# Filling the attention score stacks by transfers inside SBUF instead of through DRAM

## The chip, the cores and the metric

The program runs on the 8 cores of one Trainium2 chip. Each core computes a quarter (256 tokens) of one of two sequences and writes it out; there is no traffic between cores. The metric is the time in microseconds (us) of the slowest core.

## The reference

Four layers in a row on activations of shape [2, 1024, 128]: a state-space layer, a top-1 mixture of experts, an attention layer, and a top-2 mixture of experts. The change is in the attention layer, whose core is

```
qk = x @ w_attn.T + b_attn ; q, k = split(qk)
q, k, v = heads(q), heads(k), heads(x)       # 16 heads of 8 columns
scores = einsum('bhqd,bhkd->bhqk', q, k) / sqrt(8)
```

followed by a causal softmax, the product with v, and a second term built from the differences between the shifted values (v of the next token) and the attention output, with a key activation of its own. x is the layer-normed input. The result goes through a projection.

## The kernel before, in words

Everything of a core's sequence (1024 tokens) is kept in SBUF; each layer is a block in which the five engines run their own instruction lists and wait on semaphores.

**The score stacks.** The scores must be exact to about float32 though they are computed with bfloat16 matmuls. So q and k (each [128 columns, 1024 tokens], columns on partitions) are cut into three bfloat16 parts (`parts`), and for each head the products of six pairs of parts are stacked along the contraction dimension: `TERMS`, six terms of 8 rows, plus two shift rows at row 32, which make 50 rows (`STACK_ROWS`). The stacks `qst` and `kst` have 128 partitions: a head with an even number within its group (jp = 0) stands in partitions 0 to 49, an odd one (jp = 1) in 64 to 113. The 16 heads form 4 groups (g) of 4. Since a head's 8 rows of q and k come from other partitions than the stack wants, the parts move by DMA.

**How they are moved.** `spill` (L1140 to L1146) writes, for each of the 12 entries of `SPILLS` (operand a, part, term m), the rows of some heads to a DRAM tensor `scratch` ordered by head and row. `fill` (L1148 to L1153) reads them back for one group with four DMAs, one per operand and jp. The queue of SyncE (SP) runs: the shift rows to scratch (L1174), the spill of group 0 for the first 512 tokens, a wait, its fill, a wait for the fill of group 0's second half, the spill of the other 12 heads (12 DMAs), the two DMAs of `v_next` (L1184, L1185), a wait, the 12 fills of groups 1 to 3, and the two weight loads of the last layer (L1190). ScalarE's queue (ACT) spills and fills group 0's second 512 tokens, ahead of its share of the softmax. `v_next` is `xl` (the normed input, tokens on partitions) moved by one token: the large DMA takes partitions 1 to 127 to 0 to 126, the small one carries the last row over.

**What uses them.** A unit is one group and one half (512 tokens) of the queries: unit 0 is group 0's first half, unit 1 its second, then groups 1 (second half first), 2 and 3. TensorE (PE) computes scores for the row maxima (`maximum`, L1470, matmul L1483 and the masks' L1487), VectorE (DVE) reduces them (L1373), the maxima go back into the stack as shift rows; then PE computes transposed scores (`scores_transposed`, L1530), ACT takes the exponential (L1315), GpSimd (POOL) zeroes what lies above the diagonal (L1255), and PE multiplies by the values (`values`, L1544). PE's order over all of this is a list written by a planner (`softmax_order`), which assumes that all stacks are there. Eight `ma_scores` (L1554, copied by ACT at L1321, masked by POOL at L1235) of the second term are interleaved with the maxima of unit 1. POOL waits for `v_next` (`pool.wait_ge(s_vnext, 32)`) ahead of its first diagonal at L1255. The first maximum of each unit waits for the group's fill:

```
pe.wait_ge(s_filled[g + 1 if u else 0], FILL)
```

Of the kernel before, what the change touches and what calls it, by code (L numbers as in the profile page):

```python
# [13 lines left out]
BF16 = mybir.dt.bfloat16  # L14
# [4 lines left out]
P = 128  # L19
D = 128  # L20

L = 1024
TOK = L
# [1011 lines left out]
def attention(nc, ctx, ps, c, ins, w, s_w, loaded, x_sb, x_own, own, before, scratch, area, late, stacks, s_stacks):  # L1035
# [11 lines left out]
    def sb(n, shape, dt=F32):  # L1047
        return ctx.enter_context(nc.sbuf_tensor(f"att_{n}", shape, dt))
# [35 lines left out]
    wT = sb("wT", [P, 4, P])  # L1084
# [10 lines left out]
    s_scratch, s_filled = [sem(f"spilled_{i}") for i in range(3)], [sem(f"stacks_filled_{i}") for i in range(GROUPS + 1)]  # L1095
# [14 lines left out]
    FILL = 16 * 4  # L1110
# [29 lines left out]
    def spill(queue, heads, cols, n, spilled):  # L1140

        h = slice(heads[0], heads[-1] + 1)
        for a, part, m in SPILLS:
            made = ((s_whole, 2 * n + a + 1), (s_middle, 2 * n + a + 1), (s_parts[a], n + 1))[part]
            queue.wait_ge(*made)
            queue.dma_start(scratch[a, h, term_at(m):term_at(m) + HD, cols], parts[h.start * HD:h.stop * HD, a, part, cols]).then_inc(spilled, 16)  # L1146

    def fill(queue, g, cols, filled):  # L1148

        for jp in range(2):  # L1150
            rows = slice(HEAD_AT * jp, HEAD_AT * jp + STACK_ROWS)
            for a, stack in ((0, qst[rows, g, jp::2, cols]), (1, kst[rows, g, :, cols])):
                queue.dma_start(stack, scratch[a, g * GH + jp:(g + 1) * GH:2, :, cols].rearrange("h r t -> r h t")).then_inc(filled, 16)  # L1153
# [5 lines left out]
    def shift_rows(u, jp):  # L1159

        g, half = UNITS_OF[u]
        rows = slice(HEAD_AT * jp + TOP_AT, HEAD_AT * jp + TOP_AT + TOP_PARTS)
        return qst[rows, g, jp::2, half * CH:(half + 1) * CH], turn_bank.bitcast(BF16)[rows, :].rearrange("p (h t) -> p h t", h=PAIRS)
# [4 lines left out]
    @block.sync  # L1168
    def _(sp):
        def spill_shift_rows(heads):  # L1170

            h = slice(heads[0], heads[-1] + 1)
            for a, stack in ((0, qst[:, 0, 0, :]), (1, kst[:, 0, 0, :])):
                sp.dma_start(scratch[a, h, TOP_AT:TOP_AT + TOP_PARTS, :], stack[0:TOP_PARTS * len(heads), :]).then_inc(s_scratch[0], 16)  # L1174
# [88 lines left out]
    def _(act):  # L1263
# [5 lines left out]
        nc.scalar.activation(flat(wT[:, :, :]), bank[0], ACT.Copy).then_inc(s_wT_sb, 1)  # L1269
        for n in range(NCH):  # L1270
            act.wait_ge(s_xT, n + 1)
            nc.scalar.activation(xT[:, n * CH:(n + 1) * CH], bank[4 + n], ACT.Copy).then_inc(s_xT_sb, 1)
        for n in range(NCH):
            cols = slice(n * CH, (n + 1) * CH)
            for a, name in enumerate(("q", "k")):
                act.wait_ge(s_proj, 2 * n + a + 1)
                nc.scalar.activation(parts[:, a, 0, cols], bank[PROJ_BANKS[name] + n], ACT.Identity,
                                     bias=w["b_attn"][:, a:a + 1]).then_inc(s_whole, 1)
# [57 lines left out]
    def _(dve):  # L1336
        step = Steps(dve, s_step)
        last = Steps(dve, s_last)
        layer_norm_on_vector(nc, dve, step, NCH, NT, x_sb, xl, raw, stats, s_variance, s_deviation, s_xn)
# [3 lines left out]
        nc.vector.memset(v_next[96:, NT - 1, :], 0.0).then_inc(s_init, 1)  # L1343
# [5 lines left out]
        for n in range(NCH):  # L1349
            cols = slice(n * CH, (n + 1) * CH)  # L1350
            for a, name in enumerate(("q", "k")):
                dve.wait_ge(s_whole, 2 * n + a + 1)
                nc.vector.scalar_tensor_tensor(rest[:, a, cols], bank[PROJ_BANKS[name] + n], w["b_attn"][:, a:a + 1], parts[:, a, 0, cols],
                                               ALU.add, ALU.subtract).then_inc(s_rest, 1)
# [83 lines left out]
    def _(pe):  # L1438
# [10 lines left out]
        pe.wait_ge(s_wT_sb, 1)  # L1449
        for n in range(NCH):  # L1450
            pe.wait_ge(s_xT_sb, n + 1)
            for a, name in enumerate(("q", "k")):
                nc.tensor.matmul(bank[PROJ_BANKS[name] + n], wT[:, a, :], xT[:, n * CH:(n + 1) * CH], start=True, stop=True).then_inc(s_proj, 1)
# [16 lines left out]
        def maximum(i):  # L1470
# [4 lines left out]
            pe.wait_ge(s_filled[g + 1 if u else 0], FILL)  # L1475
# [4 lines left out]
            for h in range(heads):  # L1480
                j = first + 2 * h
                rows = head_rows(j)
                t = nc.tensor.matmul(out[:, h, :], qst[rows, g, j, qt * P:(qt + 1) * P], kst[rows, g, j // 2, k0:k0 + n], start=True, stop=not diagonal)  # L1483
# [35 lines left out]
        def scores_transposed(k):  # L1519
# [7 lines left out]
            if k >= T_BANKS:  # L1527
# [3 lines left out]
                             qst[rows, g, j, half * CH + lo:(half + 1) * CH], start=True, stop=True).then_inc(s_t, 1)  # L1531
# [144 lines left out]

def attention_loads(g):
# [8 lines left out]
def build(nc, ins, out):  # L1686

    ctx = ExitStack()
    with ctx:
# [15 lines left out]
        scratch = nc.dram_tensor("stack_rows", [2, HEADS, STACK_ROWS, TOK], BF16, kind="Internal").ap()  # L1705
# [3 lines left out]
        att_w = {name: sb(f"att_w_{name}", shape) for name, shape, _ in att_src}  # L1709
        s_att_w = sem("attention_weights")  # L1710
# [13 lines left out]
        early += [(att_w[name][...], src, s_att_w) for name, _, src in att_src]  # L1724
        early += [(top2_w[name][...], src, s_top2_w) for name, _, src in top2_src if name not in ("w1", "w2")]
# [5 lines left out]
        stacks = sb("q_stack", [P, GROUPS, GH, L], BF16), sb("k_stack", [P, GROUPS, PAIRS, L], BF16)  # L1731
# [4 lines left out]
        with ExitStack() as stage:  # L1736
            attention(nc, stage, ps, c, of("L1_attn_"), att_w, s_att_w, 16 * len(att_src), x_sb, x_own, own, before, scratch, area, late, stacks, s_stacks)
# [41 lines left out]
```

## Time and profile before

| | |
|---|---|
| median of 3 runs | 498.56 us (498.4 to 499.2) |
| the profiled execution | 502.99 us, slowest core (core 5) span 501.5 us |
| spans of the eight cores | 491.5 to 501.5 us |
| PE busy | 424.4 us (85% of the span) |
| DVE / ACT / POOL busy | 255.2 / 236.0 / 155.6 us |

How to read it: the attention layer begins at about 237 us of the profiled span and its softmax ends at about 450 us. A timeline row gives the start and the length of one or several merged instructions; in brackets stands how long the engine was idle ahead of it and what released it. PEclk is the TensorE clock that was granted, 1.0 being 2.4 GHz and 0.5 being 1.2 GHz. The DMA share is the mean over 16 DMA engines, so that one engine that is always busy shows as 0.06.

### The profile page before, as it was taken

What the parts mean: (1) busy time and instruction counts of PE and PEld (TensorE: products, weight loads), DVE (VectorE), ACT (ScalarE), POOL (GpSimd) and SP (SyncE); (2) the same over time, 40 slices, a digit from 0 to 9 for tenths busy, and PEclk for the clock granted to TensorE, in tenths of its full rate; (3) what the DMA queues carried; (4) which work ended last, traced back from release to release, by engine and by line L of the source; (5) the groups of instructions that cost most, each with busy time, mean ns of one, the idle gap of its engine ahead of it and who ended that gap; (6) DMA issues with size and microseconds to landing.
All of it is one profiled execution on the core that took longest, in us unless ns stands there. A gap on an engine that the chain in (4) does not pass through costs nothing. (4 is left out here: it accounts for less than half of the span.)

```text
span 501.5 us, 9239 instructions; the slowest of 8 cores (491.5 to 501.5 us)
## 1 busy us (share of the span) xinstructions
PE 424.4 (85%) x2476; PEld 247.9 (49%) x2476; DVE 255.2 (51%) x526; ACT 236.0 (47%) x492; POOL 155.6 (31%) x166
## 2 busy tenths in 40 slices
PE   3999698999999974998629933999999999797787
PEld 3443476767676742576324410434443434274666
DVE  5100277676667634247646740667577867200234
ACT  2243486766556303563530330575675556841161
POOL 1600037677556740013560201411052301141000
PEclk9999789999999996999765765686677679977669
DMA  6402012213212100000022435500000000000000
GB/s 132 71 1 65 25 42 65 81 68 84 66 48 81 63 0 0 2 1 1 20 75 90 153 94 145 161 2 3 1 2 2 1 1 3 1 1 1 0 1 12
DMA packets 21642, 20.88 MB, mean 42 GB/s; under 512 B 7090, under 2 KB 14411, under 8 KB 21594
## 3 DMA queue, kind: packets, MB, share of 16 engines
q1 hardware_dynamic: 19488, 19.46, 13.8%
q10 hardware_dynamic: 2106, 0.83, 0.6%
q8 instruction: 24, 0.39, 0.3%
q14 instruction: 24, 0.20, 0.1%
HBM read 16.29 MB, written 3.47 MB: 39 GB/s over the span
## 5 line engine op out<-in xcount | busy, mean ns | idle before, releaser
L1373 DVE TENSOR_REDUCE att_top<-ps 128x1 f32<-128x512 f32 (+3 forms) x160 | 92.8, 631 | 55.0 <-PE ps L1483 31.6
L1315 ACT ACTIVATE att_pT<-ps 128x512 f32<-128x512 f32 (+3 forms) x192 | 81.2, 496 | 65.6 <-PE ps L1530 64.8
L255 POOL TENSOR_TENSOR ssm_hc<-ssm_h,ssm_c_rows 128x1024 f32<-128x1024 f32 x32 | 75.3, 2355 | 58.2 <-DVE ssm_h L411 31.6
L562 PEld LDWEIGHTS ps<-ssm_diag,ssm_dtxT 128*128 128x128 f32 x512 | 63.5, 196 | 15.9 <-issue 15.9
L1483 PE MATMUL ps<-k_stack,q_stack 50*128 50x512 bf16 (+3 forms) x192 | 59.6, 399 | 8.7 <-DMA k_stack<-stack_rows 7.9
L562 PE MATMUL ps<-ssm_diag,ssm_dtxT 128*128 128x128 f32 x512 | 64.0, 280 | 1.7 <-ACT ssm_dtxT L305 1.7
L331 ACT ACTIVATE ssm_abar<-ssm_dt,ssm_neg_a 128x512 f32<-128x512 f32 x64 | 44.7, 719 | 41.9 <-DVE ssm_h L411 33.1
L1544 PE MATMUL ps<-att_pT,att_v_group 128*32 128x512 f32 (+3 forms) x384 | 50.8, 607 | 16.0 <-POOL att_pT L1255 15.7
L571 PE MATMUL ps<-ssm_hc,ident 128*128 128x512 f32 x128 | 60.3, 594 | 2.8 <-POOL ssm_hc L255 2.8
L1255 POOL TENSOR_SCALAR_AFFINE_SELECT att_pT<-att_pT 128x512 f32<-128x512 f32 x32 | 20.2, 635 | 132.3 <-ACT att_pT L1315 114.7
L1530 PE MATMUL ps<-q_stack,k_stack 50*128 50x512 bf16 (+3 forms) x192 | 54.2, 380 | 6.8 <-ACT att_pT L1315 5.0
L411 DVE TENSOR_TENSOR_SCAN ssm_h<-ssm_abar,ps 128x512 f32<-128x512 f32 x32 | 37.3, 1206 | 21.7 <-PE ps L562 19.4
L411 DVE TENSOR_TENSOR_SCAN ssm_h<-ssm_abar,ssm_h_last,ps 128x512 f32<-128x512 f32 x32 | 39.0, 1265 | 14.1 <-PE ps L562 14.1
L1530 PEld LDWEIGHTS ps<-q_stack,k_stack 50*128 50x128 bf16 x192 | 14.5, 97 | 47.4 <-issue 43.5
L1487 PE MATMUL ps<-att_above,att_query_halves 64*128 64x128 bf16 x256 | 36.1, 259 | 0.0
L1483 PEld LDWEIGHTS ps<-k_stack,q_stack 50*128 50x128 bf16 x192 | 16.9, 103 | 33.8 <-issue 28.8
L571 PEld LDWEIGHTS ps<-ssm_hc,ident 128*128 128x128 f32 x128 | 22.0, 191 | 20.2 <-issue 20.2
L314 ACT ACTIVATE ssm_diag<-ident,ssm_b_tok 128x128 f32<-128x128 f32 x96 | 30.4, 389 | 1.4 <-DVE ssm_b_tok L384 1.4
L821 PE MATMUL ps<-top_xT,parts_then_experts 128*128 128x512 f32 (+1 forms) x64 | 29.4, 597 | 1.0 <-ACT top_xT L728 0.8
L1487 PEld LDWEIGHTS ps<-att_above,att_query_halves 64*128 64x128 bf16 x256 | 25.1, 114 | 8.6 <-issue 4.3
L861 PEld LDWEIGHTS ps<-parts_then_experts,top_hidden 128*128 128x128 f32 x192 | 23.6, 191 | 5.6 <-issue 5.3
L861 PE MATMUL ps<-parts_then_experts,top_hidden 128*128 128x128 f32 x192 | 25.3, 279 | 0.3
(251 smaller groups left out, 469.3 us busy)
## 6 DMA issues: line engine op xcount, KB each, us to landing
ssm_c_rows<-c_rows SPq DMA_DIRECT2D x32, 256.0 KB, 3.1
stack_rows<-parts_then_experts SPq DMA_DIRECT2D x12, 192.0 KB
q_stack<-stack_rows SPq DMA_DIRECT2D x6, 200.0 KB
k_stack<-stack_rows SPq DMA_DIRECT2D x6, 200.0 KB
parts_then_experts<-in_L_ffn_W SPq DMA_DIRECT2D x2, 512.0 KB
parts_then_experts<-in_L_ffn_w SPq DMA_DIRECT2D x1, 1024.0 KB
x_sb<-in_L_attn_resid SPq DMA_DIRECT2D x2, 256.0 KB, 4.2
att_v_next<-att_xl SPq DMA_DIRECT2D x1, 508.0 KB
```

The source lines that it names most:

```text
L255: nc.gpsimd.tensor_tensor(hc[:, it % HC_SLOTS, :, :], h[:, it % H_SLOTS, :, :], c_rows[:, it % C_SLOTS, :].unsqueeze(1).broadcast_to([P, H ...
L331: nc.scalar.activation(abar[:, u % ABAR_SLOTS, :], dt[:, e, cols(n)], ACT.Exp, scale=neg_a[:, e, state:state + 1]).then_inc(s_abar, 1)
L411: nc.vector.tensor_tensor_scan(h[:, it % H_SLOTS, e, :], abar[:, u % ABAR_SLOTS, :], bank[DBX_BANKS[u % len(DBX_BANKS)]], before, ALU.mult ...
L562: i = nc.tensor.matmul(bank[DBX_BANKS[u % len(DBX_BANKS)]][:, t * P:(t + 1) * P], dtxT[:, n * CT4 + t, e * P:(e + 1) * P], diag[:, it % DI ...
L571: i = nc.tensor.matmul(bank[Y_BANKS_SSM[n][e]], ident[:, :], hc[:, it % HC_SLOTS, e, :], start=False, stop=state == N_STATE - 1)
L861: i = nc.tensor.matmul(to, hidden[:, u, at:at + P], w["w2"][:, u, :], start=u == units[0], stop=u == units[-1])
L1315: nc.scalar.activation(pT[:, q % PV_BUFS, j, lo:CH], t_bank[k % T_BANKS][:, lo:CH], ACT.Exp, scale=SCALE).then_inc(s_p, 1)
L1373: nc.vector.tensor_reduce(top[:, u % 2, j:j + 2 * heads - 1:2, qt % HALF, k0 // CH], scores, AX.X, ALU.max).then_inc(s_max, 1)
L1483: t = nc.tensor.matmul(out[:, h, :], qst[rows, g, j, qt * P:(qt + 1) * P], kst[rows, g, j // 2, k0:k0 + n], start=True, stop=not diagonal)
L1487: t = nc.tensor.matmul(out[:, h, n - P:], halves[both, i, :], above[both, i, :], start=False, stop=i == 1)
L1530: nc.tensor.matmul(t_bank[k % T_BANKS][:, lo:CH], kst[rows, g, j // 2, kb * P:(kb + 1) * P], qst[rows, g, j, half * CH + lo:(half + 1) * C ...
L1544: t = nc.tensor.matmul(pv_bank[32 * j:32 * (j + 1), lo:CH], vg[:, u // 2, kb, j, :], pT[:, q % PV_BUFS, j, lo:CH], start=first, stop=last)
```

## The change

The DRAM tensor is gone. The columns of the q and k projections are permuted (`w_stacked`, made by two extra ACT copies from PSUM, and the bias `b_stacked`, loaded by four small DMAs at the program's start) so that partitions 0 to 63 of a part hold the heads with jp = 0 and 64 to 127 those with jp = 1, ordered by column within the head and then by pair of heads. One DMA then moves 64 partitions of a part (512 tokens each) into 8 rows of a stack, over all 8 slots of group and pair. There are 12 such moves for each jp and half of the tokens, 48 in all, all on SP's queue. `qst` now has a slot per pair of heads, as `kst` had. The shift rows are copied from slot 0 to the seven others by four DMAs at the start. `v_next` is issued ahead of all stack DMAs, after the normed input is made. ACT issues no DMA in this layer any more. The waits of the first maximum are by half of the tokens, for all groups.

```diff
-    def spill(queue, heads, cols, n, spilled):
-
-        h = slice(heads[0], heads[-1] + 1)
+    def stack_rows(queue, n):
+
+        cols = slice(n * CH, (n + 1) * CH)
         for a, part, m in SPILLS:
             made = ((s_whole, 2 * n + a + 1), (s_middle, 2 * n + a + 1), (s_parts[a], n + 1))[part]
             queue.wait_ge(*made)
-            queue.dma_start(scratch[a, h, term_at(m):term_at(m) + HD, cols], parts[h.start * HD:h.stop * HD, a, part, cols]).then_inc(spilled, 16)
-
-    def fill(queue, g, cols, filled):
-
-        for jp in range(2):
-            rows = slice(HEAD_AT * jp, HEAD_AT * jp + STACK_ROWS)
-            for a, stack in ((0, qst[rows, g, jp::2, cols]), (1, kst[rows, g, :, cols])):
-                queue.dma_start(stack, scratch[a, g * GH + jp:(g + 1) * GH:2, :, cols].rearrange("h r t -> r h t")).then_inc(filled, 16)
+            for jp in range(2):
+                rows = slice(HEAD_AT * jp + term_at(m), HEAD_AT * jp + term_at(m) + HD)
+                queue.dma_start(stacks[a][rows, :, :, cols].rearrange("d g x t -> d (g x) t"), parts[HEAD_AT * jp:HEAD_AT * (jp + 1), a, part, cols]).then_inc(s_filled[n], 16)
...
     @block.sync
     def _(sp):
...
         sp.wait_ge(s_stacks, 2)
-        spill_shift_rows(range(HEADS))
-
-        spill(sp, range(GH), slice(0, CH), 0, s_scratch[0])
-        sp.wait_ge(s_scratch[0], 16 * (2 + len(SPILLS)))
-        fill(sp, 0, slice(0, CH), s_filled[0])
-        sp.wait_ge(s_filled[1], FILL)
-        spill(sp, range(GH, HEADS), slice(0, L), NCH - 1, s_scratch[2])
+        for jp in range(2):
+            rows = slice(HEAD_AT * jp + TOP_AT, HEAD_AT * jp + TOP_AT + TOP_PARTS)
+            for stack in stacks:
+                slots = stack[rows, :, :, :].rearrange("r g x t -> r (g x) t")
+                others = GROUPS * PAIRS - 1
+                sp.dma_start(slots[:, 1:, :], slots[:, 0:1, :].broadcast_to([TOP_PARTS, others, L])).then_inc(s_shift_rows, 16)
+        sp.wait_ge(s_xn, NCH)
         sp.dma_start(v_next[0:P - 1, :, :], xl[1:P, :, :]).then_inc(s_vnext, 16)
         sp.dma_start(v_next[P - 1:P, 0:NT - 1, :], xl[0:1, 1:NT, :]).then_inc(s_vnext, 16)
-        sp.wait_ge(s_scratch[2], 16 * len(SPILLS))
-        for g in range(1, GROUPS):
-            fill(sp, g, slice(0, L), s_filled[g + 1])
+        for n in range(NCH):
+            stack_rows(sp, n)
+        for n in range(NCH):
+            sp.wait_ge(s_filled[n], 2 * FILL)
         for tile, src, done in late:
             sp.dma_start(tile, src).then_inc(done, 16)
...
         act.wait_ge(s_wT, 1)
         nc.scalar.activation(flat(wT[:, :, :]), bank[0], ACT.Copy).then_inc(s_wT_sb, 1)
+        for a in range(2):
+            nc.scalar.activation(w_stacked[:, a, :].rearrange("p (j d x) -> p j d x", j=2, d=HD),
+                                 bank[0][:, a * P:(a + 1) * P].rearrange("p (x j d) -> p j d x", j=2, d=HD), ACT.Copy).then_inc(s_wT_sb, 1)
...
         nc.scalar.preload_act_table_set("exp_and_others")
-        act.wait_ge(s_scratch[0], 16 * (2 + len(SPILLS)))
-        spill(act, range(GH), slice(CH, L), 1, s_scratch[1])
-        act.wait_ge(s_scratch[1], 16 * len(SPILLS))
-        fill(act, 0, slice(CH, L), s_filled[1])
-
...
+        nc.vector.memset(v_next[96:, NT - 1, :], 0.0).then_inc(s_init, 1)
         layer_norm_on_vector(nc, dve, step, NCH, NT, x_sb, xl, raw, stats, s_variance, s_deviation, s_xn)
         dve.wait_ge(s_w, loaded)
...
-        nc.vector.memset(v_next[96:, NT - 1, :], 0.0).then_inc(s_init, 1)
...
-            pe.wait_ge(s_filled[g + 1 if u else 0], FILL)
+            for c in range(UNITS_OF[u][1] + 1):
+                pe.wait_ge(s_filled[c], 2 * FILL)
+            pe.wait_ge(s_shift_rows, 16 * 4)
```

The projections use `w_stacked` and `b_stacked` in place of `wT` and `b_attn`, the matmuls of L1483 and L1530 read `qst[rows, g, j // 2, ...]` in place of `qst[rows, g, j, ...]`, and FILL is now 16 times the 12 entries of `SPILLS`.

## Rows read from the trace of the kernel before

**Rows 1.** Span and mean granted clock of the slowest core.

```profile
core 5: 501.5 us, clock 0.835
```

**Rows 2.** Who waited for whom, 240 to 330 us: total, times, longest.

```profile
POOL att_pT L1255 <- DMA att_v_next<-att_xl: 17.6, 1, 17.6
...
PE ps L1544 <- POOL att_pT L1255: 15.0, 1, 15.0
PE ps L1483 <- DMA k_stack<-stack_rows: 7.9, 3, 6.6
```

**Rows 3.** Timeline of PE: start, us, instruction, idle before it.

```profile
262.20 0.26 PE L1483 MATMUL ps<-k_stack,q_stack 50*128 50x128 bf16 x1 [6.58 <-DMA k_stack<-stack_rows]
...
269.02 2.08 PE L1554 MATMUL ps<-att_qa_heads,att_ka_groups 128*128 128x512 f32 x2
271.78 1.06 PE L1483 MATMUL ps<-k_stack,q_stack 50*128 50x512 bf16 x3 [0.69 <-DMA k_stack<-stack_rows]
...
278.94 1.34 PE L1554 MATMUL ps<-att_qa_heads,att_ka_groups 128*128 128x512 f32 x2
...
293.60 0.30 PE L1487 MATMUL ps<-att_above,att_query_halves 64*128 64x128 bf16 x2
308.89 1.93 PE L1544 MATMUL ps<-att_pT,att_v_group 128*32 128x512 f32 x8 [14.98 <-POOL att_pT L1255]
...
312.00 1.05 PE L1483 MATMUL ps<-k_stack,q_stack 50*128 50x512 bf16 x3 [0.64 <-DMA k_stack<-stack_rows]
```

**Rows 4.** Timeline of SP's queue: start, us, transfers issued.

```profile
237.38 0.65 SPq L1174 DMA_DIRECT2D stack_rows<-q_stack  x1
...
247.08 8.34 SPq L1146 DMA_DIRECT2D stack_rows<-parts_then_experts  x12
256.94 0.32 SPq L1153 DMA_DIRECT2D q_stack<-stack_rows  x1
...
271.66 10.10 SPq L1146 DMA_DIRECT2D stack_rows<-parts_then_experts  x12
281.81 0.66 SPq L1184 DMA_DIRECT2D att_v_next<-att_xl  x1
282.51 9.26 SPq L1185 DMA_DIRECT2D att_v_next<-att_xl  x1
291.87 0.53 SPq L1153 DMA_DIRECT2D q_stack<-stack_rows  x1
...
293.08 3.10 SPq L1153 DMA_DIRECT2D q_stack<-stack_rows  x1
...
308.47 8.16 SPq L1190 DMA_DIRECT2D parts_then_experts<-in_L_ffn_w  x2
```

**Rows 5.** Transfers by issuing line: duration of the issue, ns min/median/max.

```profile
L1146 SPq DMA_DIRECT2D stack_rows<-parts_then_experts x24: 590/710/794, 247.1 to 281.0; - x24
...
L1153 ACTq DMA_DIRECT2D k_stack<-stack_rows x2: 447/454/462, 267.6 to 268.5; - x2
```

**Rows 6.** Transfers by size: issues, KB each.

```profile
stack_rows<-parts_then_experts SPq DMA_DIRECT2D x12, 192.0 KB
...
att_v_next<-att_xl SPq DMA_DIRECT2D x1, 508.0 KB
stack_rows<-parts_then_experts SPq DMA_DIRECT2D x12, 32.0 KB
```

**Rows 7.** Stretches: us, PE, PEld, DVE, ACT, POOL busy, PEclk, DMA share, GB/s.

```profile
276.00:282.00 6.00, 6.00 (x33) 2.88 (x29) 4.99 (x10) 2.00 (x3) 1.57 (x3) 0.74 0.71 233
284.50:291.00 6.50, 5.55 (x25) 2.04 (x24) 4.28 (x9) 2.38 (x5) 1.90 (x3) 0.81 0.07 25
295.00:318.00 23.00, 8.47 (x58) 3.14 (x58) 3.55 (x8) 2.85 (x8) 2.54 (x5) 0.50 0.56 153
```

**Rows 8.** Timeline of DVE and ACT before the first projections.

```profile
242.16 1.11 DVE L82 TENSOR_SCALAR att_xl<-x_sb,att_stats 128x128 f32<-128x128 f32 x4
...
244.60 0.60 ACT L1272 ACTIVATE att_xT<-ps 128x512 f32<-128x512 f32 x1 [0.71 <-PE ps L1447]
```

More of the change, by code:

```diff
@@ L1032, in softmax_order, with attention @@
     return order
-def attention(nc, ctx, ps, c, ins, w, s_w, loaded, x_sb, x_own, own, before, scratch, area, late, stacks, s_stacks):
+def attention(nc, ctx, ps, c, ins, w, s_w, loaded, x_sb, x_own, own, before, area, late, stacks, s_stacks):
     def sb(n, shape, dt=F32):
@@ L1094, in attention @@
     s_masks, s_init, s_vnext = sem("masks"), sem("edges_initial"), sem("v_next")
-    s_scratch, s_filled = [sem(f"spilled_{i}") for i in range(3)], [sem(f"stacks_filled_{i}") for i in range(GROUPS + 1)]
+    s_filled, s_shift_rows = [sem(f"stacks_filled_{n}") for n in range(NCH)], sem("shift_rows_initial")
     s_s, s_max, s_top, s_topT, s_topT_sb = sem("scores"), sem("maxima"), sem("top_parts"), sem("top_transposed"), sem("top_sbuf")
@@ L1277, in _ @@
                 nc.scalar.activation(parts[:, a, 0, cols], bank[PROJ_BANKS[name] + n], ACT.Identity,
-                                     bias=w["b_attn"][:, a:a + 1]).then_inc(s_whole, 1)
+                                     bias=w["b_stacked"][:, a:a + 1]).then_inc(s_whole, 1)
             for a in range(2):
@@ L1448, in _ @@
             i.then_inc(s_xT, 1)
-        pe.wait_ge(s_wT_sb, 1)
+        pe.wait_ge(s_wT_sb, 3)
         for n in range(NCH):
@@ L1452, in _ @@
             for a, name in enumerate(("q", "k")):
-                nc.tensor.matmul(bank[PROJ_BANKS[name] + n], wT[:, a, :], xT[:, n * CH:(n + 1) * CH], start=True, stop=True).then_inc(s_proj, 1)
+                nc.tensor.matmul(bank[PROJ_BANKS[name] + n], w_stacked[:, a, :], xT[:, n * CH:(n + 1) * CH], start=True, stop=True).then_inc(s_proj, 1)
         for n in range(NCH):
@@ L1482, in maximum @@
                 rows = head_rows(j)
-                t = nc.tensor.matmul(out[:, h, :], qst[rows, g, j, qt * P:(qt + 1) * P], kst[rows, g, j // 2, k0:k0 + n], start=True, stop=not diagonal)
+                t = nc.tensor.matmul(out[:, h, :], qst[rows, g, j // 2, qt * P:(qt + 1) * P], kst[rows, g, j // 2, k0:k0 + n], start=True, stop=not diagonal)
                 if diagonal:
@@ L1530, in scores_transposed @@
             nc.tensor.matmul(t_bank[k % T_BANKS][:, lo:CH], kst[rows, g, j // 2, kb * P:(kb + 1) * P],
-                             qst[rows, g, j, half * CH + lo:(half + 1) * CH], start=True, stop=True).then_inc(s_t, 1)
+                             qst[rows, g, j // 2, half * CH + lo:(half + 1) * CH], start=True, stop=True).then_inc(s_t, 1)
         def values(q):
@@ L1674, in top2_loads, with stacked_bias @@
     ]
+def stacked_bias(g):
+    by_row = g["b_attn"].rearrange("(a x j d) -> a j d x", a=2, j=2, d=HD)
+    return [(jp, a, by_row[a, jp]) for jp in range(2) for a in range(2)]
 def attention_loads(g):
@@ L1724, in build @@
         early += [(att_w[name][...], src, s_att_w) for name, _, src in att_src]
+        early += [(att_w["b_stacked"][jp * P // 2:(jp + 1) * P // 2, a:a + 1], src, s_att_w) for jp, a, src in stacked_bias(of("L1_attn_"))]
         early += [(top2_w[name][...], src, s_top2_w) for name, _, src in top2_src if name not in ("w1", "w2")]
@@ L1736, in build @@
         with ExitStack() as stage:
-            attention(nc, stage, ps, c, of("L1_attn_"), att_w, s_att_w, 16 * len(att_src), x_sb, x_own, own, before, scratch, area, late, stacks, s_stacks)
+            attention(nc, stage, ps, c, of("L1_attn_"), att_w, s_att_w, 16 * (len(att_src) + 4), x_sb, x_own, own, before, area, late, stacks, s_stacks)
         with ExitStack() as stage:
```

16 lines of the change are left out of this document (6 added, 10 removed).

## The prediction

> **What bounds the kernel now.** I read the cores first: the slowest is core 5 with a span of 501.5 us [rows 1]. The profiled execution took 502.99 us, 4.4 us above the median of 498.56 us. I make the sum in the profiled execution's time and apply the difference to the median.
>
> Next the waits around the edit [rows 2]. PE waited twice for long. It waited 7.9 us for the stacks, 6.6 us of it ahead of the very first score. And it waited 15.0 us for the masks of the exponentials, because POOL, which makes them, was itself waiting 17.6 us for v_next. The timeline of PE [rows 3] gives the dates: first score at 262.20 us, unit 1 from 271.78 us, last score before the long stop at 293.60 us, next matmul at 308.89 us. Nothing ran in that stop on any computing engine for most of it, so its 15.0 us are on the path, whole.
>
> Then SP's queue [rows 4]. v_next is issued at 281.81 us and has landed at about 308 us, 26 us later. Why so slow, the stretches say [rows 7]: while only it moved, 284.5 to 291 us, the DMA share was 0.07 and the rate 25 GB/s. One engine of sixteen is 0.0625. So the 508 KB [rows 6] go through one DMA engine and need 508 KB / 25 GB/s = 20.8 us. The spill just ahead, 96 partitions of 12 heads, had a share of 0.71, near the 0.75 of twelve engines [rows 7]. The small v_next DMA behind it holds SP's queue for 9.26 us, and the 12 fills that follow are issued from 291.87 us to just before 308.47 us, 1.38 us each, with single issues of 3.10 us [rows 4], where an unhindered fill costs 0.45 us [rows 5]. The fill of group 1, issued from 291.87 us on, was waited for until 312.00 us [rows 3]. I read that as: whatever is queued behind v_next on its engine waits for it, and SP is held as well.
>
> **The change, part by part.**
>
> *Removed: the long stop.* v_next will be issued when the normed input is there, 242.16 + 1.11 = 243.3 us [rows 8], and be home by 270 us, 20 us before POOL wants it. The 15.0 us go, and the 0.6 us wait at 312.00 us [rows 3], since the stacks of all groups come together: -15.6 us.
>
> *Removed: ACT's 16 DMAs.* ACT stood idle there for want of scores, so this gains nothing; only if ACT were busy then would it be worth up to 16 x 0.6 us.
>
> *Moved: the start of unit 1.* This is the disputed term. Unit 1 needs both halves of the tokens, so all 48 stack DMAs. PE's list is in order, so behind this first maximum stand seven of eight ma_scores, all exponentials and so ACT, DVE and POOL. SP's queue now is: four copies of shift rows from 237.4 us (about 0.6 us each as L1174 in [rows 4], done by 240 us, within the wait for the normed input), v_next, its last row, then the 48.
>
> v_next is issued at 243.3 us, plus 0.17 us or so for the DVE memset now put first: 243.5 us. By the old course (281.81 us to 308.1 us) it would be home at 269.8 us; by 20.8 us of pure transfer from 244.8 us at 265.6 us. I take 267.7 us, the middle. Up to there SP is held as before; in the old tail it got 12 DMAs out, so I give it 12 again. That leaves 36.
>
> What does one cost? It moves 64 KB, with 64 pieces of 1 KB, and source and destination are cut differently, as in a spill. 12 spills of 32 KB and 32 pieces took about 0.6 to 0.7 us each (8.34 us for 12), and 12 of 192 KB and 96 pieces took 10.10 us, 0.84 us each [rows 4, 6]. The low end is a fill's 0.45 us [rows 5], whose two sides are cut alike. The high end: 64 KB into only 8 partitions. No row shows a transfer into so few; the slowest mover in the trace is the single engine at 25 GB/s [rows 7], and two such engines' worth would need 1.31 us. Nearest by its form is the spill, between its two sizes: 0.74 us. 36 x 0.74 = 26.6 us, so the last is issued at 294.3 us; a spill's end to the fill behind it was 1.5 us (255.42 to 256.94 us) [rows 4], so unit 1 starts at 295.8 us instead of 271.78 us: +24.0 us.
>
> Unit 0 needs 24 of them: 267.7 + 12 x 0.74 + 1.5 = 278 us instead of 262.2 us. Its maxima took 7 us before unit 1's could start, so it is done at 285 us, ahead of 295.8 us. This costs nothing more.
>
> Here a rule weighs against the change. The row first: v_next, 127 partitions, ran on one engine, the spill of 12 heads on twelve [rows 7]. The Trainium skill, "DMA: Bandwidth & Descriptors", section "Why a DMA increments its semaphore by 16 and not by 1", says that the engine count is the largest number up to 16 that divides the slowest dimension on both sides; for 8 rows against 64 it would be 8, engine 0 among them, so that every stack DMA queues behind v_next; the trace agrees with 1 and with 12, and the sum would be the same.
>
> *Clock.* From 295 to 318 us, in the stop and behind it, PE was granted 0.50; it was 0.81 before. A pair of ma_scores matmuls took 2.08 us at 269.02 us and 1.34 us at 278.94 us, when the clock had risen [rows 3, 7]. Without the stop some 10 us of work there go faster, at most by a third: -3.5 us. In exchange unit 1 begins after 10 idle us: +2.0 us. Net -1.5 us, my roughest term; its ends are -4 and +2.
>
> *Small parts.* Two ACT copies of 128 columns: the one of 512 columns takes 0.60 us, and ACT is idle 0.71 us ahead of the second copy of x transposed [rows 8]; they delay the parts by some 0.3 us, while SP is still held by v_next. Cost nothing; without that cover 0.3 us. Four tiny bias DMAs at the start lie ahead of more than 20 us in which SP has nothing to issue. The matmuls keep their shapes.
>
> **Sum:** +24.0 + 0.2 - 15.6 - 1.5 = +7.1 us: 510.1 us in the profiled execution's time, 505.7 us against the median.
>
> **The rivals.**
>
> *A. Few destination partitions (slower still).* If all engines of a stack DMA write into the same 8 partitions, and these take in no more than two engines' 50 GB/s, each DMA costs 1.31 us. 12 fit into the tail, then 267.7 + 36 x 1.31 + 1.5 = 316.4 us: +44.6 us for the start, +27.7 us in all, 526 us. If DMAs with jp 0 and jp 1, which alternate, overlap in part, it is 512 to 524 us. For it: nothing in the trace shows that 8 partitions can take more. Against it: nothing shows that they can't. The Trainium skill, "SBUF — State Buffer", section "Door 1: The DMA port swizzle", has the rule: transfers go through ports that belong to fixed sets of partitions, a port taking some 27 GB/s, and 8 neighbouring partitions reach two of them, which by estimate is 1.2 us per DMA; no run here shows it yet.
>
> *B. SP is let go early (faster).* v_next's engine is idle when it is issued, unlike before, and an issue may cost as a fill's. Then SP is free at 243.5 + 0.66 + 9.3 = 253.5 us, 48 x 0.45 us end at 275.1 us, and what decides is v_next's engine: if it takes an eighth of each DMA, 384 KB after 265.6 us, 15.7 us, so 281.3 + 1.5 = 282.8 us. +11.0 us for the start, -5.9 us in all: 492.7 us. It decides from the point where the 48 are home before 288.7 us (271.78 + 15.6 + 1.5 - 0.2). Against it: the 3.10 us issues that 9 idle engines did not prevent.
>
> *C. No change.* SP's pace lies between, say 0.55 us for the 36, with the end at 289 us: gain and loss cancel, 498.6 us.
>
> *D. The change doesn't do what it says:* v_next still late. It would have to take 50 us; I give it nothing.
>
> **Chances:** forecast 0.40 (its own range 501 to 511 us), A 0.33, B 0.20, C 0.07. A measurement of this kernel tells about 0.2% from no change. Slower by over 0.2%: the forecast, but for a margin of 0.01, and A, 0.72; within 0.2%: C and that margin less a little for B's edge, 0.07; faster: B, 0.21. The predicted time is the forecast's, 505.7 us. The range of 8 in 10 goes from 493 us (B's value and up) to 524 us (A without its last part).
>
> **What would show it.** Right: no wait of POOL for v_next; PE's first score near 278 us and unit 1's near 296 us, both waiting for stack DMAs; one DMA engine busy alone from 245 us; stack issues near 0.74 us after 268 us. Rival A: DMA share far above what the moved GB/s need, a rate near 50 GB/s, issues of 1.2 us and more. Rival B: issues of 0.45 us and unit 1 before 288 us. The forecast is wrong if unit 1 starts before 289 us, or if a wait other than for stacks takes the place of the long stop.

## The result and the profile after

The changed kernel takes 524.56 us (median of 4 runs) against 498.88 us before: ratio 1.0499, interval 1.0451 to 1.0546. It is slower by 25.7 us, where I forecast 7.1 us. The profiled execution took 522.69 us, against 502.99 us before; they lie only 19.7 us apart, since the one before stood 4.1 us above its median and this one stands 1.9 us below. In some executions, whatever the kernel, the cores of one die are slowed and granted a lower clock; the ratios, and the times given for the experiments, leave these executions out.

The cores first (span, mean granted clock):

```profile
core 2: 509.0 us, clock 0.876
core 3: 521.2 us, clock 0.843
...
core 5: 510.1 us, clock 0.866
```

The slowest core is now core 3. Core 5, the slowest before [rows 1], rose by 8.6 us only. Among the cores of this run the span follows the granted clock, but between the two kernels the clock does not explain the difference: core 5 was granted more than before (0.866, it had 0.835) and still takes longer.

The waits of core 3, 240 to 360 us (total, times, longest):

```profile
PEld ps L1473 <- issue: 48.0, 41, 27.7
...
PE ps L1473 <- DMA k_stack<-parts_then_experts: 31.2, 2, 27.5
```

and one line of the kernel before, core 5, over the same stretch:

```profile
PEld ps L1483 <- issue: 20.5, 20, 6.8
```

POOL's 17.6 us for v_next and PE's 15.0 us for the masks [rows 2] are gone. PE's wait for the stacks grew from 7.9 to 31.2 us. And one row has grown: PE's weight loads of the score matmuls (L1473, L1483 before) stood idle 48.0 us in 41 pieces for "issue", that is for nothing that the profile shows, where it was 20.5 us in 20 pieces. The longest piece, 27.7 us, is the idle time ahead of the first score; the number of pieces is what is new.

The timeline of PE on core 3, which answers to [rows 3]:

```profile
282.78 0.26 PE L1473 MATMUL ps<-k_stack,q_stack 50*128 50x128 bf16 x1 [27.51 <-DMA k_stack<-parts_then_experts]
...
289.60 2.07 PE L1544 MATMUL ps<-att_qa_heads,att_ka_groups 128*128 128x512 f32 x2
295.35 1.51 PE L1473 MATMUL ps<-k_stack,q_stack 50*128 50x512 bf16 x3 [3.68 <-DMA k_stack<-parts_then_experts]
...
317.74 1.94 PE L1534 MATMUL ps<-att_pT,att_v_group 128*32 128x512 f32 x8
```

First score at 282.78 us (before: 262.20), unit 1 at 295.35 us (before: 271.78), first product with the values at 317.74 us (before: 308.89). So 23.6 us were lost up to unit 1, and 14.7 us of them won back by the first product. SP's queue on the same core, which answers to [rows 4]:

```profile
243.52 0.68 SPq L1173 DMA_DIRECT2D att_v_next<-att_xl  x1
244.24 8.71 SPq L1174 DMA_DIRECT2D att_v_next<-att_xl  x1
253.06 8.36 SPq L1148 DMA_DIRECT2D q_stack<-parts_then_experts  x6
261.52 5.49 SPq L1148 DMA_DIRECT2D k_stack<-parts_then_experts  x6
...
275.93 3.98 SPq L1148 DMA_DIRECT2D q_stack<-parts_then_experts  x6
...
291.27 1.26 SPq L1148 DMA_DIRECT2D k_stack<-parts_then_experts  x2
```

v_next is issued at 243.52 us, its last row holds SP for 8.71 us, the first 12 stack transfers are issued by 267.0 us (1.16 us each), the other 36 by 292.5 us (0.71 us each, and 0.66 us in the row from 275.93 us). The stretches (us, PE, PEld, DVE, ACT, POOL busy, PEclk, DMA share, GB/s), beside [rows 7]:

```profile
246.00:252.00 6.00, 5.38 (x15) 2.47 (x13) 4.47 (x6) 4.47 (x8) 5.71 (x4) 1.00 0.06 22
270.00:282.00 12.00, 0.00 (x0) 0.00 (x0) 0.00 (x0) 0.00 (x0) 0.00 (x0) 0.50 0.40 98
```

From 246 to 252 us one DMA engine works alone (0.06), as forecast. From 270 to 282 us the core only moves stacks, at 98 GB/s, with all computing engines idle and PE at the low clock level.

The rest of the loss lies behind the first product. The last product with the values, on the slowest core before:

```profile
460.01 0.42 PE L1544 MATMUL ps<-att_pT,att_v_group 128*32 128x128 f32 x8 [0.71 <-POOL att_pT L1255]
```

and after:

```profile
479.70 0.43 PE L1534 MATMUL ps<-att_pT,att_v_group 128*32 128x128 f32 x8 [0.71 <-POOL att_pT L1245]
```

From the first to the last product it was 460.01 - 308.89 = 151.1 us and is now 479.70 - 317.74 = 162.0 us. What follows takes 41.5 us on both. So the 19.7 us between the two slowest cores are +23.6 (start of unit 1) - 14.7 (unit 1 to the first product) + 10.8 (products). By mean over the eight cores: start of unit 1 +24.0 us, unit 1 to first product -15.0 us, products +9.0 us (147.0 to 156.0 us). The last term was not in my sum at all. A core that was granted the same clock in both shows that it isn't the clock. Core 2, all products, before:

```profile
307.73:450.20 142.47, 129.57 (x1093) 59.78 (x1094) 81.66 (x159) 86.73 (x197) 34.15 (x56) 0.88 0.08 21
```

and after:

```profile
318.38:468.73 150.35, 138.21 (x1094) 59.65 (x1094) 85.10 (x164) 89.39 (x199) 34.45 (x56) 0.88 0.01 2
```

PEclk is 0.88 in both, the instructions are as many, and the stretch is 7.9 us longer.

### The profile page after: what moved, and what is told of

Read it like the earlier page. It is cut to its first block and busy times, and to the rows that moved or that the text cites. A ratio compares the mean times of both kernels' runs of the same rounds, so it can differ in the third digit from the quotient of the medians.

```text
span 521.2 us, 9497 instructions; the slowest of 8 cores (509.0 to 521.2 us)
## 1 busy us (share of the span) xinstructions
PE 433.2 (83%) x2476; PEld 249.2 (48%) x2476; DVE 257.2 (49%) x526; ACT 238.2 (46%) x494; POOL 155.9 (30%) x166
## 5 line engine op out<-in xcount | busy, mean ns | idle before, releaser
L1361 DVE TENSOR_REDUCE att_top<-ps 128x1 f32<-128x512 f32 (+3 forms) x160 | 94.3, 633 | 68.4 <-PE ps L1477 48.6
L1303 ACT ACTIVATE att_pT<-ps 128x512 f32<-128x512 f32 (+3 forms) x192 | 82.7, 492 | 62.9 <-PE ps L1520 62.3
L1473 PE MATMUL ps<-k_stack,q_stack 50*128 50x512 bf16 (+3 forms) x192 | 62.9, 387 | 35.4 <-DMA k_stack<-parts_then_experts 31.2
L1520 PE MATMUL ps<-q_stack,k_stack 50*128 50x512 bf16 (+3 forms) x192 | 55.8, 390 | 5.5 <-ACT att_pT L1303 3.8
L1473 PEld LDWEIGHTS ps<-k_stack,q_stack 50*128 50x128 bf16 x192 | 17.8, 102 | 66.2 <-issue 64.4
L1309 ACT ACTIVATE att_ma<-ps 128x512 f32<-128x512 f32 x8 | 4.8, 597 | 51.0 <-PE ps L1544 51.0
L861 PEld LDWEIGHTS ps<-parts_then_experts,top_hidden 128*128 128x128 f32 x192 | 23.6, 191 | 5.6 <-issue 5.3
```

The source lines that it names most:

```text
L1303: nc.scalar.activation(pT[:, q % PV_BUFS, j, lo:CH], t_bank[k % T_BANKS][:, lo:CH], ACT.Exp, scale=SCALE).then_inc(s_p, 1)
L1361: nc.vector.tensor_reduce(top[:, u % 2, j:j + 2 * heads - 1:2, qt % HALF, k0 // CH], scores, AX.X, ALU.max).then_inc(s_max, 1)
L1473: t = nc.tensor.matmul(out[:, h, :], qst[rows, g, j // 2, qt * P:(qt + 1) * P], kst[rows, g, j // 2, k0:k0 + n], start=True, stop=not diag ...
L1520: nc.tensor.matmul(t_bank[k % T_BANKS][:, lo:CH], kst[rows, g, j // 2, kb * P:(kb + 1) * P], qst[rows, g, j // 2, half * CH + lo:(half + 1 ...
```

## The experiments

Sixteen kernels in four sets, each set on one chip with its own runs of the kernel before, whose medians were 498.7, 505.6, 503.3 and 497.9 us. Ratios are to the kernel before of the same set.

**Set 1. What lengthened the softmax, and what held the stacks.** I wrote ahead of the prediction that the first maximum of each unit waits for the stacks. That is wrong: in both kernels the wait stands inside `maximum(i)`, which runs for each of the 160 score items (an item is one stretch of scores for the row maxima). So the change has a second part: each item now has two or three PE waits for the stacks where it had one, beside a wait on the maxima (`s_max`) that both kernels have.

E1, the waits once per unit:

```diff
-            for c in range(UNITS_OF[u][1] + 1):
-                pe.wait_ge(s_filled[c], 2 * FILL)
-            pe.wait_ge(s_shift_rows, 16 * 4)
+            if i == 0 or i == LAST_MAX[u - 1] + 1:
+                for c in range(UNITS_OF[u][1] + 1):
+                    pe.wait_ge(s_filled[c], 2 * FILL)
+                pe.wait_ge(s_shift_rows, 16 * 4)
```

> The changed kernel, but PE waits for the stacks and the shift rows only ahead of the first score item of a unit, not ahead of each of the 160 items. Theory W (the 272 extra PE waits cost about 45 ns each): the stretch from the first to the last product with the values falls from a mean of 156 us over the cores to about 147 us, as before the change, and the time by 9 to 12 us, to about 514 us. Theory C (only the granted clock differs) and theory L (the new layout of the query stack makes PE slower): no change, 524 us, stretch 156 us.

Measured 502.9 us, ratio 1.0072 (1.0045 to 1.0098). The products took 140.2 us by mean over the cores. More than expected: by the ratios (1.0499 and 1.0072) this one edit gives back 21 of the 25 us, and its time is near my forecast of 505.7 us. The edit also takes out the one wait per item that the kernel before had, and part of the gain is clock: PE was granted 0.87 over the products, 0.83 in the changed kernel.

E2, redundant waits in the kernel before:

```diff
             pe.wait_ge(s_filled[g + 1 if u else 0], FILL)
+            for c in range(UNITS_OF[u][1] + 1):
+                pe.wait_ge(s_stacks, 2)
```

> The kernel before, with one redundant PE wait more per score item of a first half and two more per item of a second half (on a semaphore that is long satisfied), which is the number of extra waits that the change brings. Theory W: the stretch of the products grows from 147 to about 156 us and the time by 9 to 12 us, to about 509 us. Theories C and L: no change, 499 us.

Measured 513.7 us (two executions) against 498.7 us: +15.0 us for 272 waits, 55 ns each. The products took 156.1 us by mean, as in the changed kernel. The stack layout, the transfers and v_next are untouched here, so the waits alone make the longer stretch; theories C and L fall. It was more than the 9 to 12 us of theory W.

E3, v_next last:

```diff
-        sp.dma_start(v_next[0:P - 1, :, :], xl[1:P, :, :]).then_inc(s_vnext, 16)
-        sp.dma_start(v_next[P - 1:P, 0:NT - 1, :], xl[0:1, 1:NT, :]).then_inc(s_vnext, 16)
         for n in range(NCH):
             stack_rows(sp, n)
+        sp.dma_start(v_next[0:P - 1, :, :], xl[1:P, :, :]).then_inc(s_vnext, 16)
+        sp.dma_start(v_next[P - 1:P, 0:NT - 1, :], xl[0:1, 1:NT, :]).then_inc(s_vnext, 16)
```

> The changed kernel with the two transfers of the shifted values behind the 48 stack transfers instead of ahead of them. If the single DMA engine of the shifted values is what held the stack transfers (my prediction's step), they are issued from about 247 us at 0.65 us each, unit 1 starts near 281 us instead of 295 us, and the stop for the shifted values comes back small (they land near 303 us, wanted near 303 us): 510 to 515 us. Rival P (the stack transfers are slow by themselves, by their few destination partitions): unit 1 starts no earlier than 290 us and the time stays within 5 us of 524 us.

Measured 512.8 us, ratio 1.0282 (1.0234 to 1.0329). PE on core 5:

```profile
267.52 0.26 PE L1473 MATMUL ps<-k_stack,q_stack 50*128 50x128 bf16 x1 [11.40 <-DMA k_stack<-parts_then_experts]
...
284.21 1.53 PE L1473 MATMUL ps<-k_stack,q_stack 50*128 50x512 bf16 x3 [7.80 <-DMA k_stack<-parts_then_experts]
...
307.39 1.93 PE L1534 MATMUL ps<-att_pT,att_v_group 128*32 128x512 f32 x8
```

Unit 1 starts at 284.2 us instead of 295.2 us on the same core: 11 us earlier, where 14 were expected. PE had waited 11.40 and 7.80 us for the stacks, and POOL 3.7 us for v_next. The holding of SP and of the engine by v_next is real; the rest of the delay is the stack transfers themselves.

E4, one partition half after the other:

```diff
-        for a, part, m in SPILLS:
...
-            for jp in range(2):
+        for jp in range(2):
+            for a, part, m in SPILLS:
...
```

> The changed kernel, with all 12 transfers into partitions 0 to 49 first and then all 12 into 64 to 113, in each half of the tokens, instead of alternating. Rival P (8 destination partitions take some 50 GB/s, and alternating transfers only reach 100 GB/s by overlapping in pairs): the pace goes from 0.65 to about 1.3 us, the rate in the stretch after the shifted values from 100 to about 50 GB/s, unit 1 starts some 20 us later, and the time is about 545 us. Theory I (the pace is the cost of issuing, 0.65 us): nothing changes, 524 us.

Measured 525.0 us (two executions), ratio 1.053 (1.0476 to 1.0585), an interval that overlaps that of the changed kernel. In the stretch from 270 to 282 us (columns as above):

```profile
270.00:282.00 12.00, 0.00 (x0) 0.00 (x0) 0.00 (x0) 0.00 (x0) 0.00 (x0) 0.50 0.36 97
```

97 GB/s, where the changed kernel had 98. Unit 1 started 0.3 to 3 us later on the cores. Rival A as I had priced it, 1.31 us for every transfer, is not what happens. But consecutive transfers here still go to different groups of 8 rows, so an overlap of transfers that are each slow alone is not excluded.

**Set 2. v_next and its engine, tried in both kernels.**

E5, in the kernel before, v_next ahead of group 0's spill (and its memset ahead of the layer norm):

```diff
         spill_shift_rows(range(HEADS))
+        sp.wait_ge(s_xn, NCH)
+        sp.dma_start(v_next[0:P - 1, :, :], xl[1:P, :, :]).then_inc(s_vnext, 16)
+        sp.dma_start(v_next[P - 1:P, 0:NT - 1, :], xl[0:1, 1:NT, :]).then_inc(s_vnext, 16)
...
-        sp.dma_start(v_next[0:P - 1, :, :], xl[1:P, :, :]).then_inc(s_vnext, 16)
-        sp.dma_start(v_next[P - 1:P, 0:NT - 1, :], xl[0:1, 1:NT, :]).then_inc(s_vnext, 16)
```

> The kernel before with only the order changed: the two transfers of the shifted values (and the memset beside them) ahead of group 0's spill, after the normed input. Theory Q (whatever is queued behind the shifted values on their one DMA engine waits for it, and SP is held): the first score comes at about 274 us instead of 262 us, unit 1 at about 284 us instead of 272 us, the long stop of 15 us is gone, and the time is 496 to 500 us. Rival (other transfers pass it): the first score stays at 262 us and the time falls to 484 us.

Measured 503.2 us against 505.6 us, ratio 0.9961 (0.993 to 0.9992). PE on core 0:

```profile
275.58 0.26 PE L1484 MATMUL ps<-k_stack,q_stack 50*128 50x128 bf16 x1 [19.02 <-DMA k_stack<-stack_rows]
...
285.34 1.06 PE L1484 MATMUL ps<-k_stack,q_stack 50*128 50x512 bf16 x3 [0.87 <-DMA k_stack<-stack_rows]
```

The first score at 275.6 us and unit 1 at 285.3 us, within 2 us of theory Q. Whatever is queued behind v_next waits: the long stop is only moved to the front.

E6, in the kernel before, v_next cut in two, in its old place:

```diff
-        sp.dma_start(v_next[0:P - 1, :, :], xl[1:P, :, :]).then_inc(s_vnext, 16)
+        sp.dma_start(v_next[0:112, :, :], xl[1:113, :, :]).then_inc(s_vnext, 16)
+        sp.dma_start(v_next[112:P - 1, :, :], xl[113:P, :, :]).then_inc(s_vnext, 16)
```

> The kernel before with the large transfer of the shifted values cut into 112 and 15 partitions, in its old place. Theory Q: the two parts spread over 16 and 15 DMA engines and are home in some 4 us, nothing is held, the long stop of 15 us goes and nothing comes in its place: 482 to 486 us. Rival (the transfer is slow for another reason than its one engine): 499 us.

Measured 488.8 us against 505.6 us, ratio 0.9662 (0.9606 to 0.9718): 17 us faster. SP's queue on core 0:

```profile
281.42 0.60 SPq L1184 DMA_DIRECT2D att_v_next<-att_xl  x1
282.06 0.84 SPq L1185 DMA_DIRECT2D att_v_next<-att_xl  x1
282.95 1.10 SPq L1186 DMA_DIRECT2D att_v_next<-att_xl  x1
284.26 0.34 SPq L1153 DMA_DIRECT2D q_stack<-stack_rows  x1
```

The three v_next issues take 0.60, 0.84 and 1.10 us, and the first fill goes out at 284.26 us instead of 291.87 us [rows 4]. PE reaches the first product at 293.85 us without a stop. The three transfers landed 4.0, 3.7 and 3.4 us after their issue, where the whole had taken some 26 us. The 508 KB had been slow because 127 partitions went through one engine. The Trainium skill, "DMA: Bandwidth & Descriptors", section "Why a DMA increments its semaphore by 16 and not by 1", says that the count of engines must divide both slowest dimensions; the trace agrees: 127 gave a share of 0.07 [rows 7], and 112 and 15 were home in 4.0 and 3.7 us.

E7, in the kernel before, the wait once per unit:

```diff
-            pe.wait_ge(s_filled[g + 1 if u else 0], FILL)
+            if i == 0 or i == LAST_MAX[u - 1] + 1:
+                pe.wait_ge(s_filled[g + 1 if u else 0], FILL)
```

> The kernel before, with PE's wait for the filled stack only ahead of the first score item of each unit: 152 of 160 waits fewer. Theory W, with 51 to 57 ns per wait from the first two experiments (21.7 us for 424 waits, 15.5 us for 272): 8 us less, 491 us. Rival (only waits beyond some number per instruction cost): 499 us.

Measured 503.3 us against 505.6 us, ratio 0.9961 (0.9925 to 0.9998): 2.4 us for 152 waits, 16 ns each, and by the interval anything from near 0 to 25 ns. It misses the 8 us of theory W: the one stack wait of an item is cheaper than the ones added to it.

E8, the changed kernel with the edits of E1 and E6:

> The changed kernel with the waits once per unit and the shifted values cut into 112 and 15 partitions. Theory Q: SP is not held, the 48 stack transfers go out from about 248 us at 0.65 us each, unit 1 starts near 281 us instead of 295 us, no stop follows: 14 us below the first experiment, about 488 us. Rival (the stack transfers' own pace or the port limit sets unit 1): no lower than 498 us.

Measured 500.9 us against 505.6 us, ratio 0.9895 (0.9821 to 0.9968). PE on core 6:

```profile
266.64 0.26 PE L1475 MATMUL ps<-k_stack,q_stack 50*128 50x128 bf16 x1 [9.65 <-DMA k_stack<-parts_then_experts]
...
283.21 1.00 PE L1475 MATMUL ps<-k_stack,q_stack 50*128 50x512 bf16 x3 [7.68 <-DMA k_stack<-parts_then_experts]
```

Unit 1 starts at 283.2 us instead of 295 us. The start is within 3 us of what theory Q expected. The time is not: between the ratios of E1 and E8 lie 1.8% or some 9 us, where 14 us were expected, and the 500.9 us lie on the rival's side of its bound. The kernel before was 7 us slower in this set than in E1's, so the times can't be compared as they are. The profiles say where they part: unit 1 starts 12 us earlier than in E1 by mean, but the products take 149 us instead of 140 us, at a granted clock of 0.75 instead of 0.87. PE still waits 9.65 and 7.68 us for stacks: 48 transfers at 0.66 us remain.

**Set 3. How many waits, and what paces the stack transfers.**

E9 and E10 have one and two waits per item beside those once per unit (`for _ in range(1)`, `for _ in range(2)`: `pe.wait_ge(s_shift_rows, 16 * 4)`).

> The changed kernel with one PE wait per score item (on the shift rows) beside the waits once per unit; the first experiment has none, the changed kernel two or three. Theory W1 (each wait costs the same, about 51 ns): 160 x 51 ns = 8 us above the first experiment. Theory W2 (the first wait is nearly free, as 152 waits fewer gave only 2 us in the kernel before, and those beyond it cost about 57 ns each): 2 us above it.

> The same with two waits per score item. Theory W1: 16 us above the first experiment. Theory W2: 2 + 160 x 57 ns = 11 us above it. Theory C (the granted clock alone): all of these at the first experiment's ratio to the kernel before, 1.007.

Measured 513.7 us (two executions), ratio 1.0222 (1.0151 to 1.0293), and 519.7 us, ratio 1.0339 (1.0295 to 1.0383). By ratio the first wait costs 7.5 us; but E1 ran in another set, so this is weak. The second, within this set, costs 6 us or 37 ns each. E10 lies 13 us above E1 by ratio, between the 16 us of W1 and the 11 us of W2; theory C, which had all of them at 1.007, falls.

E11, two queues:

```diff
-            stack_rows(sp, n)
+            stack_rows(sp, n, 0)
...
         nc.scalar.preload_act_table_set("exp_and_others")
+        for n in range(NCH):
+            stack_rows(act, n, 1)
```

with the edits of E8; the last argument of `stack_rows` is jp.

> The changed kernel with the waits once per unit, the shifted values cut into 112 and 15 partitions, and the stack transfers of partitions 64 to 113 issued by ACT's queue from about 255 us on, those of 0 to 49 by SP's. Theory I (the pace of 0.65 us is the cost of issuing): unit 1 starts near 273 us instead of 284 us as with one queue, the time is 11 us below that run. Theory P2 (the eight engines or the few destination partitions cap the rate at the 100 GB/s seen): 48 x 64 KB at 100 GB/s is 31 us, unit 1 stays at 281 to 286 us, and the time with it.

Measured 494.4 us against 503.3 us, ratio 0.9841 (0.9797 to 0.9885). The stretches on core 2:

```profile
256.00:264.00 8.00, 0.58 (x5) 0.30 (x3) 1.42 (x2) 0.36 (x1) 5.06 (x6) 0.55 0.57 104
264.00:272.00 8.00, 1.57 (x19) 1.41 (x20) 0.67 (x2) 0.00 (x0) 0.00 (x0) 0.50 0.56 162
```

The rate rises to 162 GB/s, so 100 GB/s was no cap, and the pace of one queue was mostly that of its issues. But unit 1 starts at 279.3 us on this core (276.2 to 279.3 us over the cores), not at 273 us, and the last transfer was issued at 271.8 us: some 7 us of work were then still queued in the DMA engines, at a share of 0.56. By mean unit 1 starts at 277.8 us, 5.7 us ahead of E8. The ratio is 0.5% below that of E8, 2.7 us instead of 11 us, within both intervals. Theory I held for the rate; the start and the time came out between the two theories.

E12, the kernel before with E6 and E7:

> The kernel before with both cheap repairs: the shifted values cut into 112 and 15 partitions, and the wait for the filled stack once per unit. The long stop of 15 to 17 us goes (ratio 0.966 alone) and 2 us of waits (ratio 0.996 alone): ratio 0.960 to 0.964 to the kernel before, better than both kernels. Theory C (what is gained is given back by a lower clock): 0.97 or more.

Measured 488.4 us against 503.3 us, ratio 0.974 (0.9659 to 0.9821). It beats both kernels; it isn't shown to beat E6, whose ratio was 0.9662, and it missed the expected 0.960 to 0.964. The bound of theory C is met, but the runs do not show that the clock is the reason.

**Set 4. The price of a wait on one chip.**

> The changed kernel with the stack waits once per unit (no wait per score item beside that on the maxima), as the foot of a dose curve on one chip. Theory W1 (every wait costs about 50 ns): 8 us below the kernel with one wait per item, 21 us below the changed kernel. Theory W2 (the first is nearly free): 2 us and 21 us.

> The same with one wait per score item. W1: 8 us above the kernel without, 13 us below the changed kernel. W2: 2 us above, 19 us below.

> The changed kernel itself, on the same chip: two waits per item of a first half and three per item of a second half, 432 in all (48 items with two, 112 with three). Ratio 1.04 to 1.05 to the kernel before under both theories. Theory C (the first comparison's 5% came from its chip's clock): below 1.03.

> The changed kernel with two more waits per item, 320 more. Constant price (W1, and W2 beyond the first wait): 16 to 18 us above the changed kernel. Theory H (waits hide behind PE's work up to some number and then cost more each): above 20 us. Theory N (PE has slack again because VectorE bounds the items): below 8 us.

E13, E14 and E15 are the kernels of E1 and E9 and the changed kernel again; E16 replaces the wait on `s_shift_rows` by three of them. Measured, against 497.89 us and a mean granted clock of 0.872:

| stack waits per item | us | lowest to highest | ratio | clock |
|---|---|---|---|---|
| 0 (E13, two executions) | 506.1 | 503.25 to 508.95 | 1.015 (1.0039 to 1.026) | 0.869 |
| 1 (E14) | 507.87 | 506.86 to 512.52 | 1.0203 (1.0131 to 1.0276) | 0.862 |
| 2 or 3 (E15, the changed kernel) | 524.11 | 522.41 to 525.29 | 1.0508 (1.045 to 1.0566) | 0.853 |
| 4 or 5 (E16) | 547.82 | 544.34 to 550.21 | 1.1002 (1.0917 to 1.1088) | 0.823 |

From one to two or three waits, 272 more, it is 16.2 us, 60 ns each; from there 320 more are 23.7 us, 74 ns each. That is above the 16 to 18 us of a constant price and above the 20 us at which theory H begins. The 16.2 us lie between the 13 us of W1 and the 19 us of W2, and E15 repeats the ratio of the first comparison, so that theory C falls. Between none and one, the runs scatter more than the difference.

The granted clock falls as the waits grow, so part of these prices is clock. To leave it out, here are cores of like clock over their products, with no wait (E13, core 7), one (E14, core 7), two or three (the changed kernel, core 0 and, at 0.81, core 1) and four or five (E16, core 3):

```profile
316.54:459.68 143.14, 131.96 (x1101) 59.78 (x1101) 83.31 (x164) 87.25 (x199) 34.37 (x56) 0.84 0.01 2
317.60:463.69 146.09, 135.44 (x1102) 61.71 (x1101) 84.06 (x164) 87.56 (x199) 34.35 (x56) 0.83 0.01 2
318.61:474.75 156.14, 144.45 (x1102) 62.53 (x1101) 85.09 (x164) 89.32 (x199) 34.49 (x56) 0.83 0.01 2
315.92:473.95 158.03, 147.23 (x1102) 63.44 (x1101) 85.48 (x163) 89.55 (x198) 34.21 (x56) 0.81 0.01 2
321.66:497.42 175.76, 155.14 (x1102) 65.04 (x1101) 88.01 (x163) 90.98 (x198) 34.30 (x56) 0.80 0.01 2
```

At like clock the first wait makes the products at most 3 us longer, the next one or two 10.1 us, and the last two 17.7 us. So the waits cost time by themselves, and their price grows.

In the profile the price has its own row: the idle time of the score matmuls' weight loads "for issue" while core 2 works on the products (total, times, longest). With no wait (E13):

```profile
PEld ps L1474 <- issue: 11.0, 26, 0.8
```

with one (E14, and the kernel before):

```profile
PEld ps L1475 <- issue: 10.9, 25, 1.7
PEld ps L1483 <- issue: 13.3, 27, 2.0
```

with two or three (the changed kernel):

```profile
PEld ps L1473 <- issue: 25.3, 66, 1.7
```

with four or five (E16), where the matmuls themselves wait as well:

```profile
PEld ps L1474 <- issue: 42.4, 79, 1.7
...
PE ps L1474 <- issue: 10.3, 39, 0.5
```

With no wait it is 11.0 us, with one 10.9 or 13.3 us, with two or three 25.3 us, with four or five 42.4 + 10.3 us. Nothing releases these idles. The records of PE's sequencer, the part that works through PE's instruction list, show what fills them. Each wait is a record of its own, even when its semaphore has long been reached: for the stacks core 2 has 160 before and 432 after. Where several stand in a row they start 105 or 106 ns apart, in E16 as in the kernel before. The measured price of a wait stays below that, and I read the rest as hidden behind matmuls already handed over, which fits a price that grows with the number of waits; no run shows this separately. The first wait changes the row little, as E7 and E14 say of the time; each further one shows.

## Why the prediction was wrong, point by point

- **The long stop** (-15.6 us): right. Unit 1 to the first product is 15.0 us shorter by mean (16.9 us in E1, which has not the added waits), and no wait for v_next is left.
- **The start of unit 1** (+24.0 us, at 295.8 us): right, 295.35 us and +24.0 us by mean. Its parts: SP held until 12 transfers are out, to 267.7 us, measured 267.0 us; the price of one of the other 36, 0.74 us, measured 0.71 us; the landing after the last issue 1.5 us, measured 2.8 us. The first two made the forecast 1.8 us late and the third 1.3 us early, so that it was met to within 0.5 us by some luck. The first score, forecast at 278 us, came at 282.78 us, 7.0 us after the 24th issue instead of 1.5 us; in E8, with v_next spread, it is 2.8 us. I take it that v_next's engine had its share of the 24 transfers still to do, which I had left out of this step; no run shows which engines a stack transfer uses. Unit 1's start didn't feel it.
- **The small parts** ("The matmuls keep their shapes", cost nothing): here the prediction failed. The matmuls do keep their shapes, but each item's list of waits does not: 272 more PE waits over 160 items. I took the wait for one per unit, read that hunk for when it lets PE start and never counted the instructions. E2 prices them at 15.0 us in the kernel before, and E14 to E15 at 16.2 us in the changed one; by mean over the cores, not the slowest, it is 13 us in both. E1 gives back 21 us, since it takes out all the per-item waits and ran at a higher clock. With 16 us more my sum is +23.1 us, 521.7 us, 2.9 us short of the measured median.
- **The clock** (-1.5 us): not resolved. In the two profiled executions the granted clock over the products was 0.80 by mean before and 0.83 after. But on the chip of the fourth set the kernel before was granted 0.872 over its whole span and the changed kernel 0.853, the other way round, and the runs differ in waits too. So neither the sign nor the size of this term is shown. (The sum also has the 0.2 us of the memset twice, once in the start of unit 1 and once by itself.)
- **Removed DMAs of ACT, the two ACT copies, the bias loads**: nothing in the trace contradicts that they cost nothing. ACT issued nothing there, and unit 1's date leaves no room for them.
- **Rival A** gave 526 us, near the measured 524.6 us, by the wrong mechanism: the transfers took 0.66 us, not 1.31 us, and E4 didn't change that. **Rival B** had the date at which SP is let go, 253.5 us, right (253.06 us), but then the issues cost 1.16 us for the first 12 and 0.71 us behind them, not 0.45 us. **Rivals C and D** did not occur.
- The range ended at 524 us, and the measured time lies just outside. It is that close only because rival A had stretched the range; no case in it had a price for PE's waits.

**What stays open:** the price of the first stack wait of an item. E7 has 16 ns, E13 against E14 11 ns, E9 by ratios across sets 47 ns; the same kernel in E1 and E13 (ratios 1.0072 and 1.015) differs by as much. How much of the price is the lower clock that comes with the waits, and why the clock falls, is open too, and whether a single stack transfer is slower alone than in a row of them.

## What to carry to other kernels

A redundant wait in a loop on the engine that bounds the kernel is not free: beyond the first stack wait per item it cost 37 to 74 ns here (E10, E2, E15, E16), so a wait that can hold only once per unit belongs ahead of the first item. When a diff is priced, count the instructions of each queue, waits included, not only the work. And before moving a slow transfer, ask why it is slow: 127 partitions through one DMA engine held everything behind it wherever it was put, and cutting it into 112 and 15 made the kernel before 3.4% faster (E6).

## What the runs showed that I had not expected

- The price per wait grows with their number: 272 for 16.2 us, then 320 more for 23.7 us, on one chip. A wait for a semaphore that has long been reached still takes PE's sequencer 105 or 106 ns in a row of them, in the kernel before as in E16.
- Eight destination partitions did not hold the transfers to 50 GB/s in sequence: 98 GB/s from one queue, 162 GB/s from two (E11). The Trainium skill, "SBUF — State Buffer", section "Door 1: The DMA port swizzle", says that a transfer's rate follows the ports its partitions reach; these runs show only rows of transfers to changing groups of partitions, not one alone, and neither confirm nor refute it.
- The kernel before ran at 497.9 to 505.6 us in the four sets, with mean granted clocks from 0.873 down to 0.839, and one and the same kernel (E1, E13) at ratios of 1.0072 and 1.015, so comparisons across sets are good to about 1% at best.
